# First attention stage: softmax sums from ones beside V, score maxima added by 12-row matmuls, q and k copied together

## The edit

V is laid out with 16 output columns and 16 columns of ones or zeros for each head, so one matmul yields both the weighted values and the sum; two chunks of heads accumulate into one result, one in the lower and one in the upper 8 columns. `weigh` then has 8 matmuls instead of 16 for a chunk, and `normalize`, Ln and Exp run twice a sequence instead of four times; a VectorE `stream_shuffle` first copies the sums to the partitions of the values. `w_out` has 2 blocks instead of 4. `place_max` and `add_max` go; each pair of transposed scores gets four more matmuls, of 12 rows of maxima against rows of ones, ahead of the mask of the scores. q and k of a chunk leave PSUM in one copy. V leaves PSUM in two copies. The steps at which the engines do things move, the second normalization moves a period later, and one more period is run.

```diff
-            for p in range(SEQS - 2, SEQS + 2):
+            for p in range(SEQS - 2, SEQS + 3):
...
             def score_t_second(h, par):
...
-                    last = nc.tensor.matmul(bank_p[i][:, 256:384], k[:, 128:256], q[:, 128:256], start=False, stop=True,
-                                            skip_group_check=True)
+                    nc.tensor.matmul(bank_p[i][:, 256:384], k[:, 128:256], q[:, 128:256], start=False, stop=False,
+                                     skip_group_check=True)
+                for i in range(2):
+                    r = slice(32 * ((h + i) % 4), 32 * ((h + i) % 4) + 3 * CHUNKS)
+                    lhs, nm = head_row[r, h // 4, :], neg_maxT[par][r, :]
+                    nc.tensor.matmul(bank_p[i][:, 0:256], lhs, nm, start=False, stop=False, skip_group_check=True)
+                    last = nc.tensor.matmul(bank_p[i][:, 256:384], lhs, nm[:, 128:256], start=False, stop=True, skip_group_check=True)
                 last.then_inc(p_mm, 1)
...
-                for half in range(2):
-                    for kt in range(2):
-                        for j in range(4):
-                            h = 4 * c + j
-                            lhs = v[par][:, kt, h, :] if half == 0 else ones[:]
-                            dst = bank_o[32 * j:32 * j + 32, half * T + kt * 128:half * T + 256]
...
+                for kt in range(2):
+                    for j in range(4):
+                        h = 4 * c + j
+                        src = probs[:, h % 8, 0:256] if kt == 0 else probs[:, h % 8, 256:384]
+                        last = nc.tensor.matmul(bank_o[32 * j:32 * j + 32, kt * 128:256], v[par][:, kt, h, :], src,
+                                                start=(c % 2 == 0 and kt == 0), stop=(c % 2 == 1 and kt == 1), skip_group_check=True)
...
-                for c in range(CHUNKS):
-                    last = nc.tensor.matmul(bank_m[:, i * 128:(i + 1) * 128], oT[:, c, i * 128:(i + 1) * 128],
-                                            w_out[:, c, :], start=(c == 0), stop=(c == CHUNKS - 1))
+                for e in range(2):
+                    last = nc.tensor.matmul(bank_m[:, i * 128:(i + 1) * 128], oT[:, e, i * 128:(i + 1) * 128],
+                                            w_out[:, e, :], start=(e == 0), stop=(e == 1))
...
+            def align_den(s, e):
...
+                nc.vector.stream_shuffle(den[:], bank_o[:, 0:T], [16 + i % 16 for i in range(32)]).then_inc(den_set, 1)
...
             def period(p, par):                       # VectorE
                 for k in range(16):
-                    if k == 3 and live(p - 1):
-                        set_max(p - 1, 1 - par)
-                    if k in (5, 8) and live(p - 1):
-                        add_max(p - 1, k // 8, 1 - par)
+                    if k == 12 and live(p - 2):
+                        normalize(p - 2, 1)
                     if k % 2 == 0 and live(p):
                         row_max(p, k, par)
...
+                        if k in (1, 11):
+                            align_den(p - 2, k // 11)
+                        if k == 3:
+                            normalize(p - 2, 0)
...
-                nc.scalar.activation(slots[par][:, c, 0, :], bank_6[:, 0:T], ACT.Copy).then_inc(slots_set, 1)
-                nc.scalar.activation(slots[par][:, c, 1, :], bank_6[:, T:2 * T], ACT.Identity, bias=k_ones[:, 0:1]
-                                     ).then_inc(slots_set, 1)
+                nc.scalar.activation(slots[par][:, c].rearrange("p a t -> p (a t)"), bank_6[:], ACT.Copy).then_inc(slots_set, 1)
```

More of the change, by code:

```diff
@@ L137, in attention_stage @@
         mask_q = sb("mask_q", [128, 2, 128], BF16)
-        max_rows = sb("max_rows", [3 * HA, CHUNKS, 128], BF16)
-        k_ones = sb("k_ones", [128, 1])
+        head_row = sb("head_row", [128, CHUNKS, 128], BF16)
         sel_raw = sb("sel_raw", [128, 16 * 128])
         sel = sb("sel", [128, 2, 2, CHUNKS, 128], F32R)
-        ones = sb("ones", [128, 32])
         xn = sb("xn", [128, TILES, D])
@@ L160, in attention_stage @@
         row_maxs = [sb(f"row_max{i}", [128, 2, HA]) for i in range(2)]
[L161 to L164, removed]
+        rest1 = sb("rest1", [128, 2, 4, CHUNKS])
+        rest2 = sb("rest2", [128, 2, 4, CHUNKS])
+        parts = sb("parts", [128, 2, 128], BF16)
+        neg_maxT = [sb(f"neg_maxT{i}", [128, T], BF16) for i in range(2)]
         probs = sb("probs", [128, 8, 384])
+        den = sb("den", [128, T])
         log_den = sb("log_den", [128, T])
         inv_den = sb("inv_den", [128, T])
-        oT = sb("oT", [128, CHUNKS, T])
+        oT = sb("oT", [128, 2, T])
         pair_s, pair_p = quad[:, 0:2, 0:384], quad[:, 2:4, 0:384]
@@ L263, in _ @@
         def _(pool):
-            nc.gpsimd.memset(v[0][:], 0.0).then_inc(const_set, 1)
-            nc.gpsimd.memset(v[1][:], 0.0).then_inc(const_set, 1)
-            nc.gpsimd.memset(ones[:], 1.0).then_inc(const_set, 1)
+            for i in range(2):
+                nc.gpsimd.memset(v[i][:, :, :, 0:16], 0.0).then_inc(const_set, 1)
+                for b in range(2):
+                    for cols, value in ((slice(16, 24), 1.0 - b), (slice(24, 32), float(b))):
+                        nc.gpsimd.memset(v_half(i, b)[:, :, :, cols], value).then_inc(const_set, 1)
             nc.gpsimd.memset(eps[:], EPS).then_inc(const_set, 1)
@@ L309, in period @@
                         mask(s, h)
[L310 to L313, removed]
+                    if k == 7:
+                        add_rotated(p)
+                    if k == 9:
+                        low_part(p)
+                    if k == 13 and live(p - 3):
+                        pool.wait_ge(rstd2_set, count(p - 3, 1))
+                        norm_apply(p - 3, z[:, rows(p - 3), :], mean_var2, rstd2, z_centred, z_set)
+                    if k == 15 and live(p + 2):
                         pool.wait_ge(rstd_set, count(p + 2, 1))
@@ L333, in transpose_x @@
                 if live(s - 2):
-                    pe.wait_ge(v_set, count(s - 2, 1))
+                    pe.wait_ge(v_set, 2 * count(s - 2, 1))
                 elif live(s - 1):
@@ L343, in project_qk @@
                 if live(s - 1):
-                    pe.wait_ge(slots_set, 2 * count(s - 1, 4, 2))
+                    pe.wait_ge(slots_set, count(s - 1, 4, 2))
                 for i in range(2):
@@ L358, in project_v @@
                 else:
-                    pe.wait_ge(v_set, count(s - 1, 1))
+                    pe.wait_ge(v_set, 2 * count(s - 1, 1))
                 for i in range(TILES):
@@ L370, in spread @@
                     if live(s - 1):
-                        pe.wait_ge(slots_set, 2 * count(s - 1, 4, 3))
+                        pe.wait_ge(slots_set, count(s - 1, 4, 3))
                 else:
-                    pe.wait_ge(slots_set, 2 * count(s, 4, c - 1))
+                    pe.wait_ge(slots_set, count(s, 4, c - 1))
                     if c == 3 and live(s + 1):
@@ L384, in score_wait @@
                 if h % 4 == 0:
-                    pe.wait_ge(slots_set, 2 * count(s, 4, h // 4))
+                    pe.wait_ge(slots_set, count(s, 4, h // 4))
                 if h >= 2 or live(s - 1):
@@ L389, in score_t_wait @@
             def score_t_wait(s, h):
-                if h % 8 == 0:
-                    pe.wait_ge(mx_set, count(s, 2, h // 8))
+                if h == 0:
+                    pe.wait_ge(mT_set, count(s, 1))
                 if h >= 2 or live(s - 1):
@@ L445, in mask_scores @@
                 last.then_inc(s_mm, 1)
[L447 to L456, removed]
             def weigh(s, c, par):
@@ L461, in weigh @@
                 if c == 0:
-                    pe.wait_ge(v_set, count(s, 1))
-                if c > 0 or live(s - 1):
-                    pe.wait_ge(oT_set, count(s, 4, c - 1))
-                for half in range(2):
-                    for kt in range(2):
-                        for j in range(4):
-                            h = 4 * c + j
-                            lhs = v[par][:, kt, h, :] if half == 0 else ones[:]
-                            dst = bank_o[32 * j:32 * j + 32, half * T + kt * 128:half * T + 256]
-                            src = probs[:, h % 8, 0:256] if kt == 0 else probs[:, h % 8, 256:384]
-                            last = nc.tensor.matmul(dst, lhs, src, start=(kt == 0), stop=(kt == 1), skip_group_check=True)
+                    pe.wait_ge(v_set, 2 * count(s, 1))
+                if c == 2 or c == 0 and live(s - 1):
+                    pe.wait_ge(oT_set, count(s, 2, c // 2 - 1))
+                for kt in range(2):
[4 more added lines that the diff above has]
+                                                start=(c % 2 == 0 and kt == 0), stop=(c % 2 == 1 and kt == 1), skip_group_check=True)
                 last.then_inc(o_mm, 1)
@@ L503, in period @@
                         scores(p, k, par)
[L504 to L511, removed]
                     if k == 2 and live(p - 1):
```

(167 more changed lines are left out.)

31 lines of the change are left out of this document (15 added, 16 removed).

## What the kernel has to compute

```python
def _L0_attn_ref(x, W_qkv, W_out):          # x: layernorm(input), 32 x 256 x 128
    qkv = einsum('bti,oi->bto', x, W_qkv)   # 16 heads of 8
    q, k, v = split(...)
    q, k = _apply_rope(q, cos_sin), _apply_rope(k, cos_sin)
    scores = einsum('bhqd,bhkd->bhqk', q, k) / sqrt(8)
    scores = where(causal, scores, -inf)
    attn = softmax(scores, axis=-1)
    o = einsum('bhqk,bhkd->bhqd', attn, v)
    return einsum('bti,oi->bto', o, W_out)

x = x + _L0_attn_ref(_layernorm(x), ...)
x = x + _L0_ffn_ref(_layernorm(x), ...)     # two layers, not touched
```

## Baseline

| what | value |
|---|---|
| median of 3 runs | 2430.18 us |
| profiled execution, its own time | 2434.72 us |
| span of its trace | 2433.1 us |
| TensorE busy, whole span | 2180.5 us (90%) |
| VectorE / ScalarE / GpSimd busy, whole span | 66% / 51% / 39% |
| row maximum, 128x2<-128x256 (+1 form), mean, two a pair | 552 ns |
| exponential of a pair, mean | 807 ns |
| Ln and Exp of a softmax sum, mean each, 300 to 700 us | 383 and 417 ns |
| `normalize`, mean, 300 to 700 us | 423 ns |
| `add_max`, mean, 300 to 700 us | 683 ns |
| granted TensorE clock, 300 to 700 us | 1.00 |

### Profiler output for the unedited kernel

How to read it: one execution, slowest core, us unless ns; L and a number is a source line. 1 busy time by engine, 2 the same in 40 slices (tenths; PEclk the granted TensorE clock), 3 DMA queues, 4 the chain that set the end, 5 groups by cost and what they waited for, 6 DMA issues and landing times. The chain is left out here.

```text
span 2433.1 us, 84182 instructions
## 1 busy us (share of the span) xinstructions
PE 2180.5 (90%) x30976; PEld 1691.9 (70%) x30976; DVE 1611.2 (66%) x3793; ACT 1249.8 (51%) x2545; POOL 941.7 (39%) x1544
## 2 busy tenths in 40 slices
PE   5899999999984799999999987958999999999699
PEld 3566666666653577777777777946777777777599
DVE  3667676776662577777777756836777777777376
ACT  1666666666663344444444436834444444444386
POOL 1444454445442433333333313533333333333055
PEclk8999999999997799999999998969999999999899
DMA  3000000000001111111111101111111111111011
GB/s 108 2 1 0 0 0 0 0 0 0 0 1 31 27 29 27 26 26 26 26 26 26 26 19 33 36 42 28 28 26 26 26 26 26 26 26 27 24 31 39
DMA packets 68756, 54.51 MB, mean 22 GB/s; under 512 B 7685, under 2 KB 66865, under 8 KB 68529
## 3 DMA queue, kind: packets, MB, share of 16 engines
q1 hardware_dynamic: 68656, 53.17, 8.9%
HBM read 10.67 MB, written 8.39 MB: 8 GB/s over the span
## 5 line engine op out<-in xcount | busy, mean ns | idle before, releaser
L767 POOL TENSOR_TENSOR b_unit<-b_rot_c,b_rot_s 128x256 f32<-128x256 f32 x512 | 387.4, 777 | 810.5 <-DVE b_rot_s L1048 509.4
L553 DVE TENSOR_REDUCE a_row_max<-quad 128x2 f32<-128x256 f32 (+1 forms) x512 | 261.2, 552 | 143.2 <-PE quad L444 143.1
L1047 DVE TENSOR_TENSOR b_rot_c<-bank,b_tab_c 128x512 f32<-128x512 f32 x256 | 176.6, 690 | 224.3 <-ACT b_sq_all L1157 217.0
L274 POOL TENSOR_SCALAR_AFFINE_SELECT a_probs<-a_probs 128x256 f32<-128x256 f32 x512 | 198.7, 406 | 325.9 <-ACT a_probs L647 325.9
L1157 ACT ACTIVATE b_sq_all<-bank 128x512 f32<-128x512 f32 x256 | 152.4, 595 | 264.6 <-PE bank L818 264.6
L1011 DVE TENSOR_REDUCE b_row_max<-quad 128x4 f32<-128x512 f32 (+1 forms) x256 | 198.9, 819 | 106.1 <-PE quad L867 106.1
L647 ACT ACTIVATE a_probs<-quad 128x768 f32<-128x768 f32 x256 | 206.5, 807 | 105.9 <-PE quad L420 101.7
L1138 ACT ACTIVATE b_probs<-quad 128x1280 f32<-128x1280 f32 x128 | 158.7, 1240 | 178.0 <-PE quad L897 178.0
L816 PE MATMUL bank<-b_hT_hi,b_w_qk_hi 128*128 128x256 f32 x512 | 174.7, 341 | 34.4 <-DVE b_rot_s L1048 25.6
L1048 DVE TENSOR_TENSOR b_rot_s<-bank,b_tab_s 128x512 f32<-128x512 f32 x256 | 174.3, 681 | 0.0
L1064 DVE TENSOR_TENSOR b_heads<-b_unit,b_rep 128x512 f32<-128x512 f32 x256 | 164.3, 684 | 2.0 <-DMA b_rep<-b_rn 2.0
(11 more groups left out here) (174 smaller groups left out, 5942.9 us busy)
## 6 DMA issues: line engine op xcount, KB each, us to landing
b_rep<-b_rn SPq DMA_DIRECT2D x256, 128.0 KB, 2.6
out<-c_res SPq DMA_DIRECT2D x64, 128.0 KB, 1.8
xa<-L_attn_x_dram SPq DMA_DIRECT2D x32, 128.0 KB, 2.1
a_sel_raw<-a_sel_dram SPq DMA_DIRECT2D x1, 1024.0 KB, 7.4
b_sq_all<-b_w_qk_dram SPq DMA_DIRECT2D x2, 512.0 KB, 3.9
c_w<-c_w_dram SPq DMA_DIRECT2D x2, 342.0 KB, 3.1
b_rope<-b_rope_dram SPq DMA_DIRECT2D x1, 512.0 KB, 3.5
b_sq_all<-b_w_v_dram SPq DMA_DIRECT2D x2, 256.0 KB, 4.2
```

Source lines behind the costliest of these rows:

```text
L274: nc.gpsimd.affine_select(out=diag, in_=diag, pattern=[[0, 2], [1, 128]], compare_op=ALU.is_ge, fill=0.0, base=0, channel_multiplier=-1).t ...
L553: nc.vector.tensor_reduce(row_maxs[par][:, i, h:h + 2], pair_s[:, :, cols], AX.X, ALU.max).then_inc(max_set, 1)
L767: nc.gpsimd.tensor_tensor(g["unit"][u][:, half, :], g["rot_c"][u % 2][:, half, :], g["rot_s"][u % 2][:, 1 - half, :], ALU.add).then_inc(s_ ...
L1047: nc.vector.tensor_tensor(g["rot_c"][u % 2][:], src, g["tab_c"][:, u % 2], ALU.mult).then_inc(s_["rot"], 1)
```

## Timing with the edit

New time over old: 1.0031, so close to no change.

The changed kernel takes 2441.86 us (median of 18 runs, 2425.58 to 2451.97) against 2431.98 us for the kernel before, run beside it (18 runs, 2429.65 to 2437.31): a ratio of 1.0031, 95% interval 1.0016 to 1.0045. It is a third of a per cent slower.

What follows compares the result with a forecast made beforehand. TensorE was taken to bound the first stage, at 22.06 us a period. 5.0 us removed, 2.2 us added and 1.0 us new waiting gave about 20.3 us; 33 x 1.75 = 58 us saved, 2372 us, range 2335 to 2406 us.

Steps and rivals of the forecast that it cites:

- TensorE sets the pace: First stage: TensorE work sets the 22.06 us period, so less of it shortens the period until the row-maximum loop closes more often.
- The work that TensorE loses: TensorE, each first-stage period: 5.0 us removed, 2.2 us of maxima added, a net loss of about 2.8 us.
- the weighing: TensorE, each period: dropping the ones half saves 0.77 us, four times, 3.1 us.
- The price of the added maxima: TensorE, ahead of the mask: matmuls adding maxima cost 0.2 to 0.35 us a pair, eight pairs, 2.2 us a period.
- New waiting: TensorE, each period: later row maxima in most pairs, and 0.7 to 1 us exposed behind the sums; 1.0 us counted.
- The sum: First stage: a period of about 20.3 us, saving 1.75 us over some 33 periods, 58 us, giving 2372 us.
- The way to a slower kernel: Both chains through the sums stall row maxima, over 3 us a period, about 2440 us; slower by over 0.2%: chance 0.08.
- The later normalization and the extra period: End of the first stage: they cost a few microseconds at most.

## Afterwards

### Why the prediction was wrong

**The main cause.** In the changed kernel the TensorE clock falls to 0.50 for about 10 us, again and again, right after a stretch in which TensorE waits three times for VectorE and ScalarE. In the profiled execution this befell 11 of the 25 periods that began between 110 and 650 us, and each took about 24.07 us instead of 20.22 us: 42 us given back. Filling the stretch with eight repeated matmuls a period, which are of no use otherwise, kept the clock at 1.00 and brought the kernel to 2381.0 us, 2.1% faster than the kernel before (2432.72 us beside it); the change without them takes 2441.86 us.

**TensorE sets the pace.** Right for most of the period, wrong at step 0. With the removed half of all four weighings put back as matmuls the period was 22.04 us, as before (22.01 us), and without it 20.23 us. With three of the four put back it was 22.02 us (periods without a fall), and with that of step 0 alone 20.23 us. So three weighings gave the whole saving, about 0.6 us each, and the one at step 0 gave nothing: there TensorE, done earlier, waited for VectorE to cut the maxima.

**The work that TensorE loses, 2.8 us a period.** Somewhat large. TensorE was busy 20.09 us in a period before and 17.69 us in a full-clock period after, 2.40 us less. The term that was too large is the weighing: half of one was priced at 0.77 us, but a weighing went from 1.44 us (0.67 and 0.77) to 0.82 us, 0.62 us less, four times 2.5 us and not 3.1 us. The price of the added maxima, estimated at 0.2 to 0.35 us a pair, was right: 0.27 us.

**New waiting, 1.0 us a period.** Also large: the idle time of TensorE went from 21.98 - 20.09 = 1.89 us to 20.22 - 17.69 = 2.53 us, 0.64 us more. Its place was wrong too. It was expected behind the sums at the end of a period: shuffle, Ln, Exp and normalize, 1.6 us, of which the table gives 1.22 us and no row the shuffle (it took 0.44 us). But in the changed kernel the scores behind that chain begin without a wait (519.66 us). The waits for the cut maxima and the exponential in steps 2 to 4 (7.8 and 6.5 us from 300 to 700 us) were in no term, nor was the wait of 13.2 us ahead of the output projection that went away. Waits for a row maximum came 60 times for 142 pairs (35 times before), not in most. The errors in work and in waiting cancel: 20.3 us were forecast for a period, and 20.2 to 20.3 us were measured wherever the clock stayed.

**The sum, 33 periods x 1.75 us = 58 us, 2372 us.** This is the step that failed. The 1.75 us were right (22.01 - 20.23 = 1.78 us), the multiplication was not: it took for granted that every period runs at the full clock, as every period did before from 300 to 700 us; that TensorE, with less to do and longer waits, would be granted less was not among the terms. The runs showed 11 falls of 3.85 us in its place. Where the repeats kept the clock at 1.00, most of the sum arrived: 2381.0 us, inside the forecast range of 2335 to 2406 us and 52 us below the kernel before (from the first to the last transposition of maxima, 31 periods, 55.95 us less).

**The way to a slower kernel, stalls of the row maxima through the sums for over 3 us a period, about 2440 us.** The time came near by luck, the mechanism did not: TensorE waited for row maxima 25.2 us from 300 to 700 us, 20.3 us before, about 0.3 us more a period. What made the kernel slower was the clock.

**The later normalization and the extra period.** A few microseconds at most were forecast, and none were found: from the last transposition of maxima to the first copy of the second attention, 775.36 - 735.40 = 39.96 us before and 767.88 - 728.14 = 39.74 us after.

**Where the thin stretch comes from.** In the kernel before, step 0's weighing and a transposition of x ran while VectorE cut the maxima, and TensorE did not wait for them. Now the weighing is shorter and the transposition of x comes later, and TensorE reaches the transposition of maxima about 0.4 us too early (0.46 us ahead of the fall shown); the waits for the next row maximum and, behind Ln and Exp of the sums on ScalarE, for the next exponential come within the following 2 us. Putting back the dropped matmuls of this one weighing removed the first of these waits, and 2 of 27 periods had a fall instead of 11 of 25: 2387.83 us. Putting back the other three weighings instead, three times as many matmuls, left 5 falls at the same place: 2456.3 us. It stays open whether the idle time or the few matmuls of the stretch matter, why matmuls added elsewhere made the falls rarer, and what sets the periods in which one comes, since the three waits stand in periods without a fall too.

### What to carry to other kernels

When a change takes work from TensorE, look for the stretch where its waits will now lie close together, and ask whether the clock will hold there, before the saved time is multiplied by the number of periods. Work dropped where TensorE then waits for another engine saves nothing: here the eight matmuls dropped at step 0 saved no time, and without them the clock fell more often (11 periods against 2). Compare the granted clock of the stages first of all; the busy share hides the loss, because slow matmuls count as busy (90% before, 89% after). Where the clock falls behind one stretch, a few matmuls without use in the waits of that stretch can be worth more than they cost: here 0.9 us of matmuls a period bought some 60 us.

### What the runs showed of the hardware

The clock fell although no single wait in the stretch ahead was longer than 0.46 us; in the kernel before, waits for a row maximum of up to 0.9 us left it at 1.00 from 300 to 700 us. It had only its two levels there: 0.50 from 503.60 to 513.70 us, with TensorE busy 9.99 of 10.10 us, and 1.00 from 513.90 to 537.90 us. The Trainium skill, "TensorE: Matmul & The Clock Gate", section "A second HAM failure mode: psum-queue depth-cycling", tells of a kernel whose TensorE pauses so often and so briefly between groups of matmuls that its clock swings between the half and the full rate. This case's trace agrees, with pauses of 0.35 to 0.46 us and 11 falls.

A period with a fall takes about a fifth longer: some 10 us at half the clock lengthened it by 3.85 us. TensorE was busy 4.28 us longer in it (21.97 against 17.69 us) and idle 0.43 us less (2.10 against 2.53 us). The changed kernel's times spread wider than those of the kernel before, 26 us against 8 us over 18 runs each.

The Trainium skill, "Trainium Kernel Development and Optimization", section "Performance Expectations", calls the busy time of matmuls a bad measure of how near a kernel is to its limit, because matmuls are pipelined. Here it is a bad measure for another reason: from 300 to 700 us it stood at 91% before and 90% after, while the granted clock went from 1.00 to 0.86.
